# A 33-row tail of a contraction padded with zero rows to 65 rows

## The edit

The buffer of the tail values gets 65 partitions instead of 33. At the start GpSimd clears it and the third part of the transposed probabilities, and the engines that write these buffers, or that come before them, wait for four clears instead of two. The tail matmul takes 65 rows of both; rows 33 to 64 stay zero for the whole run. The copies that fill the 33 rows, and all transfers, are unchanged.

```diff
+TAIL_ROWS = 65
...
-        Vtail = sb("Vtail", [TAIL, TB, KW])
+        Vtail = sb("Vtail", [TAIL_ROWS, TB, KW])
...
+            sp.wait_ge(zero_done, 4)
             sp.wait_ge(vlast_evac, 1)
             sp.dma_start(vlast_dram, O[0:B, :]).then_inc(vlast_out, 16)
...
             pool.memset(top_last[:], GONE).then_inc(zero_done, 1)
-            pool.wait_ge(zero_done, 2)
+            pool.memset(Vtail[:], 0.0).then_inc(zero_done, 1)
+            pool.memset(probsT[:, :, 2, :], 0.0).then_inc(zero_done, 1)
+            pool.wait_ge(zero_done, 4)
...
-                pe.matmul(out, probsT[0:TAIL, g % 2, 2, :], Vtail[:, j, cols],
+                pe.matmul(out, probsT[0:TAIL_ROWS, g % 2, 2, :], Vtail[:, j, cols],
                           start=False, stop=True).then_inc(av_done, 1)
...
+            act.wait_ge(zero_done, 4)
             act.wait_ge(vlast_filled, 1)
...
-            dve.wait_ge(zero_done, 2)
+            dve.wait_ge(zero_done, 4)
```

## The computation

```python
# x: (64, 32, 512), ctx: (64, 257, 512); H = 16 heads, KV = 4, HD = 96, G = H // KV = 4
latents = _layernorm(x)
hidden = jnp.concatenate([ctx, latents], axis=1)          # 257 + 32 = 289 rows
q = (latents @ Wq.T).reshape(b, 32, H, HD)
k = (hidden @ Wk.T).reshape(b, 289, KV, HD)
v = (hidden @ Wv.T).reshape(b, 289, KV, HD)
...
scores = jnp.einsum('bkgqd,bksd->bkgqs', q, k) * scale
attn = jax.nn.softmax(scores, axis=-1)
out = jnp.einsum('bkgqs,bksd->bkgqd', attn, v)            # contraction over 289 rows
x = x + out.reshape(b, 32, H * HD) @ Wo.T
```

## The kernel as it stood

| | |
|---|---|
| time, median of 3 runs | 2243.41 us (2241.38 to 2246.32) |
| span of the profiled execution | 2243.0 us |
| TensorE matmuls busy | 2172.1 us (97%), 11044 records |
| TensorE weight loads busy | 1546.4 us (69%) |
| VectorE / ScalarE / GpSimd busy | 1308.7 / 700.5 / 209.0 us |
| granted TensorE clock, mean | 0.988 |
| tail matmul of attention times values (L355) | 512 records, mean 310 ns, 117.4 us |
| second full matmul of the three (L354) | 512 records, median 275 ns |

### Its profile

One profiled execution on the slowest core, in us unless ns is written; L12 is line 12 of the kernel. 1 busy time (PEld: TensorE's weight loads), 2 busy tenths in 40 slices (PEclk: granted clock), 3 DMA queues, 4 the chain that ended last, 5 costly groups with the idle time before them and its releaser, 6 DMA issues. The chain is left out here.

```text
span 2243.0 us, 33933 instructions
## 1 busy us (share of the span) xinstructions
PE 2172.1 (97%) x11044; PEld 1546.4 (69%) x11044; DVE 1308.7 (58%) x4451; ACT 700.5 (31%) x1989; POOL 209.0 (9%) x230
## 2 busy tenths in 40 slices
PE   7999999999999999999999999999899999879998
PEld 5777677777767777776767777776566666465665
DVE  4736446473644647374554747364557777667885
ACT  2333233233333323233332423333223232212222
POOL 0000000000000000000000000000133333223332
PEclk9999999999999999999999999999899999979999
DMA  7100000010000000000000101011010000000000
GB/s 276 29 20 26 19 22 28 22 28 13 28 22 22 28 13 28 22 28 22 22 19 22 28 22 28 19 32 63 3 41 1 1 0 0 29 1 20 15 19 24
DMA packets 44344, 62.16 MB, mean 28 GB/s; under 512 B 4481, under 2 KB 40001, under 8 KB 43394
## 3 DMA queue, kind: packets, MB, share of 16 engines
q1 hardware_dynamic: 44290, 61.45, 8.6%
HBM read 54.00 MB, written 4.29 MB: 26 GB/s over the span
## 5 line engine op out<-in xcount | busy, mean ns | idle before, releaser
L315 PE MATMUL psLane<-hid,WkT 128*128 128x289 f32 x1536 | 407.5, 410 | 0.0
L322 PE MATMUL psLane<-WvT,hid 128*128 128x384 f32 x1024 | 352.0, 489 | 0.0
L315 PEld LDWEIGHTS psLane<-hid,WkT 128*128 128x128 f32 x1536 | 282.2, 189 | 78.2
L501 ACT ACTIVATE probs<-psLane,nmax 128x289 f32<-128x289 f32 x256 | 126.0, 497 | 455.8 <-DVE nmax L603 455.8
L322 PEld LDWEIGHTS psLane<-WvT,hid 128*128 128x128 f32 x1024 | 188.0, 190 | 112.6
L469 ACT ACTIVATE KT<-psLane 96x289 f32<-96x289 f32 (+2 forms) x384 | 155.5, 405 | 190.3 <-PE psLane L315 188.1
L615 DVE TENSOR_TENSOR O<-psLane,rinv 128x384 f32<-128x384 f32 x64 | 35.7, 558 | 271.1 <-PE psLane L355 248.8
L641 DVE MAX8 top<-work 128x8 f32<-128x257 f32 x512 | 180.3, 415 | 2.7
L305 PE MATMUL psLane<-xnT,WqT 128*128 128x128 f32 x1536 | 178.1, 276 | 0.0
L305 PEld LDWEIGHTS psLane<-xnT,WqT 128*128 128x128 f32 x1536 | 174.0, 192 | 1.7
L381 PE MATMUL psLane<-WoT,OT 128*128 128x512 f32 x384 | 170.2, 600 | 1.4 <-DVE OT L621 1.4
(11 more groups left out here) (185 smaller groups left out, 3248.5 us busy)
## 6 DMA issues: line engine op xcount, KB each, us to landing
hid<-in_ctxT SPq DMA_DIRECT2D x64, 514.0 KB, 3.8
y<-X SPq DMA_DIRECT2D x16, 256.0 KB, 2.1
X<-in_x SPq DMA_DIRECT2D x1, 3840.0 KB, 14.2
WqT<-in_WqT SPq DMA_DIRECT2D x4, 768.0 KB, 11.3
WoT<-in_WoT SPq DMA_DIRECT2D x1, 3072.0 KB, 21.0
Vtail<-Vlat SPq DMA_DIRECT2D x64, 48.0 KB
w_qkv<-in_w_qkv SPq DMA_DIRECT2D x2, 1536.0 KB, 6.4
w_ffn<-in_w_ffn SPq DMA_DIRECT2D x2, 1024.0 KB, 8.5
```

The source lines that it names most:

```text
L315: mm = pe.matmul(out[:, 0:S], WkT[:, c, P * k:P * k + P], hid[:, j, c, :], start=(c == 0), stop=(c == DC - 1))
L322: mm = pe.matmul(out[:, 0:KW], hid[:, j, c, P * s:P * s + P], WvT[:, c, :], start=(c == 0), stop=(c == DC - 1))
L501: act.activation(probs[:, g, :], psS[:, g % 2, 0:S], ACT.Exp, bias=nmax[:, g:g + 1], scale=XSCALE, accum_out=rsum[:, j % 2, g:g + 1]).then ...
```

## Expected

TensorE was taken to bound the kernel where the change acts. 256 tail pairs x 0.23 us, about 59 us, less some 3 us for waits on ScalarE, gave 2187 us, 8 times in 10 between 2178 and 2204.

## Measured

New time over old: 0.9619, so faster.

The kernel takes 2158.53 us instead of 2244.78 us (medians of four runs each on one chip), a ratio of 0.9619 with a 95% interval of 0.9605 to 0.9633: 86 us, or 3.8%, faster. The forecast was 2187 us, 56 us faster than the 2243 us known then, with a range down to 2178; the gain is half as large again. Thirteen more runs of the kernel before lie in two groups, 2240 to 2242 us at a mean granted clock of 0.991 and 2245 to 2247 us at 0.988, so a median depends on how many runs of each it holds.

What follows compares the result with a forecast made beforehand.

Steps and rivals of the forecast that it cites:

- TensorE sets the time of the stage: From 600 to 1000 us TensorE is busy 399.88 of 400 us, so the distance between its starts counts.
- the padding closes the gaps: At the tail pair of matmuls, 65 rows should be treated like the 96-row contraction, closing gaps of 0.23 us per pair.
- the way out ends where the next group starts: Around the tail, 0.31 us to its start plus 0.39 us to the next group: 0.70 us for four matmuls.
- four undisturbed matmuls take 0.47 us: On TensorE, 116.4 us per 1000 undisturbed matmuls of 128 columns, so about 0.47 us for four.
- waits on ScalarE's probability copies would take 3 us back: A faster TensorE will meet waits on ScalarE's probability copies; some 3 us taken off the gain.
- the clears at the start cost under 1 us: Two added GpSimd clears run while TensorE waits for its first weights; under 1 us expected.

## Looking back

### Why the direction was right and the size too small

The main cause of the 86 us: a contraction of 33 or 64 rows between contractions of 96 or 128 rows holds TensorE up twice, at the switch into it and at the switch out of it. With 33 rows the stage paid this at each of its 256 tails, 0.33 us where it was measured; with 65 rows it pays nothing. With 64 rows the time was back at 2241.5 us (ratio to the kernel before 0.9993), with 65 it was 2158.5 us. Compared at the same mean granted clock, 0.991, the kernels with 64 and 65 rows took 2241.0 and 2158.1 us: 83 us, or 0.32 us per tail. The other 3 us or so go with the clock: in the profile of the kernel before it was granted at half (1.2 GHz) for a stretch at the end of the first stage, where the last output projection took 13.26 us instead of 10.57 us.

That TensorE sets the time of the stage, so that every gap closed counts in full: right. From 60 to 1500 us it was busy 1439.5 us before and 1439.4 us after, and the waits before its weight loads did not grow. The waits of its loads on ScalarE's copies of the probabilities (us in total, times, longest us) read, before and after,

```profile
PEld psLane L353 <- ACT probsT L509: 9.9, 33, 0.3
```
```profile
PEld psLane L357 <- ACT probsT L513: 10.0, 33, 0.3
```

That the padding closes the gaps since 65 rows are treated like the 96 rows of the scores: right as far as the times show it. The 65-row load starts 0.08 us ahead of its matmul, while the matmuls in front of it still run. The 33-row load had started together with its matmul, at 644.37 us. With the 33-row tails of two of the four groups of heads put side by side, so that a quarter of the switches fell away, the kernel took 2223.2 us, 22 us less; with 65 rows the same move changed nothing (2158.4 us). So the price belongs to the switch and not to the 33 rows. The Trainium skill has a rule that fits in "TensorEngine Tiling (Array Packing)", Key Properties: changing the tiling mode, not just the tile, drains TensorE. Its Tiling Modes list a two-way row split of 64 rows each, and the times with 64 and 65 rows agree with a border there. That a plain matmul of 33 or 64 rows counts as such a mode is a reading: the runs show the border, and a price of about 0.17 us per switch, but not the state of the array.

That the way out ends where the next group starts: this is the step that failed. The forecast measured from the start of the second full pair to that of the first matmul behind the tail, 0.70 us, and priced the gaps at 0.23 us per tail. But that first matmul itself was still held up: the first K matmul behind a tail took 511 ns with 33 rows and 436 ns with 65, and the start of the second came as much later. These 75 ns appear in no distance between the starts taken. Over 256 tails this is 19 us. The way in had shown the same 75 ns inside the tail, whose first matmul took 347 ns and whose second 272 ns, and the distance to the next group held it already.

That four undisturbed matmuls take 0.47 us: a smaller miss of the same term. That price came from a sum of busy time over 1000 matmuls, 116.4 us, and not from starts. After the change the four are 0.44 us apart (613.34 to 613.78), and 256 x 0.03 = 8 us more were won.

That waits on ScalarE's probability copies would take 3 us back: wrong, they stayed at 10 us. The sum with the measured terms is 256 x (0.26 + 0.075) = 86 us, where the forecast had 256 x 0.23 - 3 = 56 us. That it meets the measured 86 us so exactly is in part chance: at equal clock all tails together brought 83 us, so the place measured is a little dearer than the average.

That the clears at the start cost under 1 us: the kernel with 64 rows in the tail, which has both, took no longer than the kernel before; a cost under 1 us would not show in these times. GpSimd's own rows in the changed kernel show the clears over by 2.46 us, before its next work, the root for the first norm:

```profile
0.84 1.37 POOL L269 MEMSET Vtail<- 65x1536 f32 x1
2.15 0.31 POOL L270 MEMSET probsT<- 128x256 f32 x1
5.56 0.56 POOL L276 TENSOR_TENSOR rstd<-veps,neghalf 128x1 f32<-128x1 f32 x1 [3.10 <-DVE veps L575]
```

### What to carry to other kernels

In a stream of full-row matmuls, look for a small contraction whose weight load starts together with its matmul instead of ahead of it: here, with 33 and with 64 rows, it was held up on both sides. Zero rows that lifted it to 65 cost nothing measurable: the same number of matmuls, and two clears of 1.7 us on an engine that was idle. Where padding is not possible, put such contractions side by side, so that one way in and one way out serve several of them; one pair per batch brought 22 us here. To price a gap, measure from a start before it to one well after it, here that of the second matmul behind the tail, and not to the first start behind it. Before a difference of a few microseconds is explained, compare the granted clock of the two profiles in the stretches that should be equal.

### What the runs showed of the hardware

The way into a tail of 33 rows costs about the same as the way out of it. On the way in the start of the tail is 0.31 - 0.22 = 0.09 us late and its first matmul 347 - 272 = 75 ns longer. On the way out the next start is 0.39 - 0.22 = 0.17 us late, 0.075 us of which is that longer tail matmul, and the first matmul behind is 75 ns longer again. That is about 0.17 us each.

The second matmul of a 33-row tail is loaded ahead again: with two 33-row tails side by side the four loads take 0.52 us as one block, from 647.52 to 648.04 us, while their matmuls run until 648.20 us. Loading ahead thus works among the 33-row matmuls as among the full ones, and stops only between the two kinds.

Few columns are no such case. In the changed kernel the probabilities are turned by transposes, each one record in the trace, four with 128 output rows and two with 33, in between one another. They still run as one block, which the view names by its first shape:

```profile
619.02 0.82 PE L345 MATMUL psLane<-ident,probs 128*128 128x128 f32 x6
```

Six matmuls of 0.27 us in 0.82 us are starts 0.11 us apart ((0.82 - 0.27) / 5), the distance of undisturbed full ones.
